# Last stage of an expert layer: six results per token added by halves into the base, four load buffers, shared work two pairs ahead

## The edit

The reduction over the six rows becomes four adds: rows 3 to 5 onto rows 0 to 2 in the load buffer, row 2 onto `base`, row 1 onto row 0, and row 0 onto `base`. The result stays in `base` and is stored from there, so `total` and its waits for finished stores are gone. GpSimd's adds for the patch rows have the same form. There are four load buffers, and a buffer is free once both of a pair's final adds are done. The shared work of pairs 3 and 4 is placed ahead of the loop, and in the loop the shared work runs five pairs ahead of the sum in place of three.

```diff
--- before.py
+++ after.py
@@ -1678,7 +1678,8 @@
 def combine(nc, es, sb, bank, a, out, v):
 
     base, results = v["base"], v["results"]
-    RING = 3
+    RING = 4
+    AHEAD = EARLY + 2
     with ExitStack() as local:
         def lsb(name, shape, dt=F32):
             return sb(name, shape, dt, local)
@@ -1687,23 +1688,21 @@
             return local.enter_context(nc.semaphore(name))
 
         got = lsb("got", [P, RING, 3, KE, D])
-        total = lsb("total", [P, RING, 3, D])
         shared = Shared(nc, sb, bank, local, v, "_late", EARLY)
         loaded = [sem(f"loaded{u}") for u in range(RING)]
-        sum_ready = sem("sum_ready5")
+        halves, thirds, pairs = sem("halves"), sem("thirds"), sem("pairs")
         total_ready = sem("total_ready")
         patch_sums = sem("patch_sums")
         patch_ready = sem("patch_ready")
-        out_done = [sem(f"out_done{u}") for u in range(RING)]
+        out_done = sem("out_done")
 
         def store(act, n):
-            u = n % RING
             act.wait_ge(total_ready, n + 1)
             act.wait_ge(patch_ready, n + 1)
             for w in range(2):
                 b = 2 * n + w
-                act.dma_start(out[b, NP_:L, :], total[:, u, w, :]).then_inc(out_done[u], 16)
-                act.dma_start(out[b, 0:NP_, :], total[w * NP_:(w + 1) * NP_, u, 2, :]).then_inc(out_done[u], 16)
+                act.dma_start(out[b, NP_:L, :], base[:, 3 * n + w, :]).then_inc(out_done, 16)
+                act.dma_start(out[b, 0:NP_, :], base[w * NP_:(w + 1) * NP_, 3 * n + 2, :]).then_inc(out_done, 16)
 
         with nc.Block() as block:
             @block.sync
@@ -1711,8 +1710,8 @@
                 for n in range(PAIRS):
                     u = n % RING
                     if n >= RING:
-                        sp.wait_ge(sum_ready, n - RING + 1)
-                        sp.wait_ge(patch_sums, 3 * (n - RING + 1))
+                        sp.wait_ge(total_ready, n - RING + 1)
+                        sp.wait_ge(patch_ready, n - RING + 1)
                     at = KE * 3 * P * n
                     sp.dma_start(got[:, u, 0:2, :, :], results[at:at + 2 * P * KE, :].rearrange("(t p k) d -> p t (k d)", t=2, k=KE)
                                  .rearrange("p t (k d) -> p t k d", k=KE)).then_inc(loaded[u], 16)
@@ -1726,53 +1725,55 @@
 
             @block.scalar
             def _(act):
+                for n in range(EARLY, AHEAD):
+                    shared.silu(act, n)
                 for n in range(PAIRS):
-                    if EARLY + n < PAIRS:
-                        shared.silu(act, EARLY + n)
+                    if AHEAD + n < PAIRS:
+                        shared.silu(act, AHEAD + n)
                     if n > 0:
                         store(act, n - 1)
                 store(act, PAIRS - 1)
-                for u in range(RING):
-                    act.wait_ge(out_done[u], 16 * 4 * len(range(u, PAIRS, RING)))
+                act.wait_ge(out_done, 16 * 4 * PAIRS)
 
             @block.gpsimd
             def _(po):
 
                 for n in range(PAIRS):
                     u = n % RING
-                    g, o = got[0:T2, u, 2, :, :], total[0:T2, u, 2, :]
+                    g, o = got[0:T2, u, 2, :, :], base[0:T2, 3 * n + 2, :]
                     po.wait_ge(loaded[u], 16 * 2 * (n // RING + 1))
                     po.tensor_tensor(g[:, 0:3, :], g[:, 0:3, :], g[:, 3:6, :], ALU.add).then_inc(patch_sums, 1)
-                    po.wait_ge(patch_sums, 3 * n + 1)
-                    if n >= RING:
-                        po.wait_ge(out_done[u], 16 * 4 * (n // RING))
-                    po.tensor_tensor(o, g[:, 0, :], g[:, 1, :], ALU.add).then_inc(patch_sums, 1)
-                    po.wait_ge(patch_sums, 3 * n + 2)
-                    po.tensor_tensor(o, o, g[:, 2, :], ALU.add).then_inc(patch_sums, 1)
-                    po.wait_ge(patch_sums, 3 * n + 3)
                     if EARLY <= n:
                         po.wait_ge(shared.added, 2 * (n - EARLY + 1))
-                    po.tensor_tensor(o, o, base[0:T2, 3 * n + 2, :], ALU.add).then_inc(patch_ready, 1)
+                    po.wait_ge(patch_sums, 3 * n + 1)
+                    po.tensor_tensor(o, o, g[:, 2, :], ALU.add).then_inc(patch_sums, 1)
+                    po.tensor_tensor(g[:, 0, :], g[:, 0, :], g[:, 1, :], ALU.add).then_inc(patch_sums, 1)
+                    po.wait_ge(patch_sums, 3 * n + 3)
+                    po.tensor_tensor(o, o, g[:, 0, :], ALU.add).then_inc(patch_ready, 1)
 
             @block.vector
             def _(ve):
 
+                for n in range(EARLY, AHEAD):
+                    shared.hidden(ve, n)
+                    shared.add(ve, n)
                 for n in range(PAIRS):
                     u = n % RING
-                    if EARLY + n < PAIRS:
-                        shared.hidden(ve, EARLY + n)
-                    if n >= RING:
-                        ve.wait_ge(out_done[u], 16 * 4 * (n // RING))
+                    g, o = got[:, u, 0:2, :, :], base[:, 3 * n:3 * n + 2, :]
+                    if AHEAD + n < PAIRS:
+                        shared.hidden(ve, AHEAD + n)
                     ve.wait_ge(loaded[u], 16 * 2 * (n // RING + 1))
-                    ve.tensor_reduce(total[:, u, 0:2, :], got[:, u, 0:2, :, :].rearrange("p t k d -> p t d k"), AX.X,
-                                     ALU.add).then_inc(sum_ready, 1)
+                    ve.tensor_tensor(g[:, :, 0:3, :], g[:, :, 0:3, :], g[:, :, 3:6, :], ALU.add).then_inc(halves, 1)
                     if n >= EARLY:
                         ve.wait_ge(shared.added, 2 * (n - EARLY + 1))
-                    ve.wait_ge(sum_ready, n + 1)
-                    ve.tensor_tensor(total[:, u, 0:2, :], total[:, u, 0:2, :], base[:, 3 * n:3 * n + 2, :],
-                                     ALU.add).then_inc(total_ready, 1)
-                    if EARLY + n < PAIRS:
-                        shared.add(ve, EARLY + n)
+                    ve.wait_ge(halves, n + 1)
+                    ve.tensor_tensor(o, o, g[:, :, 2, :], ALU.add).then_inc(thirds, 1)
+                    ve.tensor_tensor(g[:, :, 0, :], g[:, :, 0, :], g[:, :, 1, :], ALU.add).then_inc(pairs, 1)
+                    ve.wait_ge(thirds, n + 1)
+                    ve.wait_ge(pairs, n + 1)
+                    ve.tensor_tensor(o, o, g[:, :, 0, :], ALU.add).then_inc(total_ready, 1)
+                    if AHEAD + n < PAIRS:
+                        shared.add(ve, AHEAD + n)
 
 
 def kernel(**inputs):
```

## The program it belongs to

```python
def _L0_ffn_ref(hidden_states, Wr, sWg, sWu, sWd, Wg, Wu, Wd):   # E = 64, K = 6, NS = 2
    ...
    for e in range(NS):
        shared = shared + _swiglu_ffn(x, sWg[e], sWu[e], sWd[e])
    ...
    for e in range(E):
        routed = routed + _swiglu_ffn(x, Wg[e], Wu[e], Wd[e]) * gate[:, e:e + 1]
    out = (shared + routed + x).reshape(B, S, d)
    return out
h = h + _L0_ffn_ref(_layernorm(h, axis=-1), ...)
```

## Where the time went without the edit

| what | value |
|---|---|
| median of 3 runs | 809.72 us (809.3 to 811.62) |
| the profiled execution | 812.85 us, its span 811.0 us |
| busy over the span | PE 502.2, DVE 606.7, ACT 440.5, POOL 504.1 us |
| first load of the last stage issued | 768.07 us into the span |
| first reduction of the last stage starts | 774.83 us |
| last add of the last stage | starts at 807.38 us, 0.42 us long |

### Profiler output for the unedited kernel

The page is one execution under the profiler, slowest core; times in us unless marked ns, Lnnn a source line. Parts: engine busy times, 40 slices in busy tenths (PEclk is TensorE's granted clock), DMA queues, the critical chain, the costliest instruction groups (busy, mean ns, idle before and its releaser), DMA issues. The chain is left out here.

```text
span 811.0 us, 16783 instructions
## 1 busy us (share of the span) xinstructions
PE 502.2 (62%) x3126; PEld 405.9 (50%) x3127; DVE 606.7 (75%) x3138; ACT 440.5 (54%) x1464; POOL 504.1 (62%) x628
## 2 busy tenths in 40 slices
PE   6054667676655757556465646577777776876172
PEld 3044455555544535445443334576767666775051
DVE  2939999999999998999997334466757656656088
ACT  1046877878777787778685430345544544544010
POOL 1033323468788686887868677177777777777353
PEclk9566567756777767678865558799998999999597
DMA  5089900001010010100101172344444444443195
GB/s 193 0 325 258 184 2 1 1 21 36 23 45 31 20 42 14 46 29 20 43 24 52 47 260 66 96 133 119 140 130 131 139 120 130 130 130 91 38 286 167
DMA packets 59243, 76.23 MB, mean 94 GB/s; under 512 B 11417, under 2 KB 48802, under 8 KB 58306
## 3 DMA queue, kind: packets, MB, share of 16 engines
q1 hardware_dynamic: 42304, 49.37, 22.2%
q0 software_dynamic: 12096, 24.37, 8.8%
q10 hardware_dynamic: 4802, 2.06, 1.0%
HBM read 43.74 MB, written 32.01 MB: 93 GB/s over the span
## 5 line engine op out<-in xcount | busy, mean ns | idle before, releaser
L1493 POOL DMA_INDIRECT results<-y,dest x186 | 180.0, 968 | 73.8 <-issue 47.0
L511 PE MATMUL b_pt<-ident,e_all 128*82 128x128 f32 x168 | 61.3, 376 | 141.5 <-POOL e_all L877 141.5
L1184 POOL DMA_INDIRECT dispatch<-rec,rows_i x126 | 123.4, 979 | 38.7 <-issue 37.2
L1520 PE MATMUL b_gu<-xT,w_now 128*128 128x128 f32 x744 | 107.3, 291 | 14.3 <-DVE w_now L1608 13.8
L1570 ACT ACTIVATE y<-b_y,rec 128x128 f32<-128x128 f32 x186 | 58.5, 368 | 99.2 <-PE b_y L1530 72.3
L511 PEld LDWEIGHTS b_pt<-ident,e_all 128*82 128x82 f32 x168 | 26.9, 160 | 165.1 <-issue 157.9
L1520 PEld LDWEIGHTS b_gu<-xT,w_now 128*128 128x128 f32 x744 | 98.3, 206 | 16.8 <-issue 12.2
L967 DVE MATCH_REPLACE8 work<-top,work 128x164 f32<-128x164 f32 x336 | 101.7, 312 | 0.0
L877 POOL TENSOR_TENSOR e_all<-e_all,work 128x492 f32<-128x492 f32 x56 | 68.9, 1231 | 39.0 <-ACT e_all L752 38.3
L1624 DVE SCALAR_TENSOR_TENSOR chosen<-rec,before 128x64 f32<-128x64 f32 x186 | 40.5, 228 | 68.0 <-issue 45.0
L1530 PE MATMUL b_y<-w_d,hid 128*128 x372 | 65.5, 301 | 36.5 <-DVE hid L1613 26.6
(11 more groups left out here) (259 smaller groups left out, 1278.1 us busy)
## 6 DMA issues: line engine op xcount, KB each, us to landing
rec<-dispatch SPq DMA_DIRECT2D x186, 96.5 KB
w_gu<-in_w_gu SPq DMA_DIRECT2D x6, 1408.0 KB, 13.6
dispatch<-zeros SPq DMA_DIRECT2D x1, 6176.0 KB, 52.7
got<-results SPq DMA_DIRECT2D x8, 768.0 KB
w_d<-in_w_d SPq DMA_DIRECT2D x5, 704.0 KB, 8.5
results<-y,dest POOLq DMA_INDIRECT x186
dispatch<-rec,rows_i POOLq DMA_INDIRECT x126
patches<-in_patches SPq DMA_DIRECT2D x6, 288.0 KB, 6.2
```

What stands on the lines that cost most here:

```text
L511: pe.transpose(b_pt[0:HK, 0, t, :], pr[:, 0:HK], ident[:, :])
L1184: po.indirect_dma_start(self.dispatch, bass.IndirectOffsetOnAxis(rows[0:m, t, k:k + 1], 0), rec[0:m, t, :], None).then_inc(sent, 16)
L1493: po.indirect_dma_start(results, bass.IndirectOffsetOnAxis(dest[:, j, t:t + 1], 0), y[:, j, t, :], None).then_inc(stored[j], 16)
L1520: last = pe.matmul(b_gu[j % 3][:, half, t, :], w_now[:, j % 3, t, half * D:(half + 1) * D], xT[:, j, t, :], start=True, stop=True)
```

## Measured

The edit cost 0.62% of the run time.

| kernel | median | ratio to the kernel before, 95% interval |
|---|---|---|
| before | 809.51 us (6 runs) | 1 |
| changed | 814.33 us (6 runs) | 1.0062 [1.0043, 1.0081] |

A forecast was written before the change was run, and what follows sets the result against it. The prediction took the last stage to be held by VectorE, with the load queue and the shared experts' products also on its chain of waits. It summed 809.7 - 0.3 + 3.5 to 812.9 us, range 808 to 816.

The forecast's parts named there:

- The sum of one pair: VectorE in the last stage: large add 0.95 us, all four adds about 2.3 us, against about 3.25 us before.
- The shared chain: Last stage: five late shared pairs, period 4.93 us; two sums fit between links, last hidden product ends about 1.4 us earlier.
- The order by itself: End of the last stage: six sums remain where four did, ending at 807.5 us against 807.8 us before.
- The wait for GpSimd: Last stage's end: GpSimd's adds for pairs 5, 6 and 7 hold VectorE 1.0 to 1.5 us each, about +3.5 us.
- The strongest way to the other side: GpSimd's adds mostly fall into gaps and the shared chain tightens more than counted: about 807 us; faster had chance 0.15.
- The mechanism: VectorE's adds with two SBUF operands slow where they meet GpSimd's: 1.00 us against 0.42 alone; the reduction never showed this.
- the rest: Last stage without the waits for GpSimd: cheaper sums, shared chain and six remaining sums together, -0.3 us.

## Afterwards

### Why the prediction held, and where its terms were off

The forecast was 812.9 us, slower, within 808 to 816 us; measured were 814.33 us against 809.51 us, a ratio of 1.0062 [1.0043, 1.0081]. A second comparison, on another chip, gave 813.02 us against 812.46 us and a ratio of 1.0007 [0.9993, 1.0021], which can't be told from no change. "The stage" is the last stage, from its first gate product to the end of its last VectorE add; "the tail" is its part behind the last hidden product of the shared experts.

The main cause, stated outright: putting two more shared pairs ahead of the first sum leaves six sums of a pair's results, not four, behind the last hidden product (VectorE's product of the gate and up results), and the cheaper adds do not earn that back because they wait for GpSimd's adds. With the reduction kept and only the order changed, the last stage grew from 39.68 to 45.24 us (+5.56) and the kernel was at 1.0052 of its time. With that order, the halved adds in place of the reduction and GpSimd's adds cut to 4 of 128 columns, the stage was 39.19 us (-6.05). With GpSimd's adds whole, which is the changed kernel, it was 43.24 us (+4.05). These are three steps from one kernel to the other, so they sum to +3.56 us. With the halved adds kept and the shared work put back to three pairs ahead the kernel was at 0.9978 [0.9960, 0.9995], just faster than before. The four buffers came with the halved adds in all of these, and their part was not measured alone.

**The sum of one pair.** Forecast: 0.95 us for the large add and 2.3 us for all four, against 3.25 us for the reduction and its short add. With GpSimd's adds narrowed the four took 2.26 us and the large one 0.95 us. This was right. The Trainium skill, "VectorE: DVE Perf Modes", in its section on the TRN2 errata, gives (N+151)/0.96 ns for an fp32 add; by it the estimate for 768 elements is 957 ns and for 256 elements 424 ns. This case's traces agree, with means of 953 and 417 to 425 ns.

**The shared chain.** Forecast: the shared experts' products of the last five pairs follow each other at 4.93 us, only two sums fit between them, and the last hidden product ends 1.4 us earlier, as VectorE's first sum no longer holds up the second pair. The period was 4.93 to 4.96 us, from the first down product on, and two sums stood between. From TensorE's first down product (the last product of a pair's shared work) to the first sum of the tail it took 19.52 us in both traces of the changed kernel, against 20.96 us in the first trace of the kernel before: 1.4 us, as forecast. Against its second trace it is 0.6 us (20.12): there the first reduction began 0.8 us behind that product, and not 1.5 us. Measured from the start of the stage the gain was less steady: 25.06 and 25.30 us after, 26.21 and 25.89 us before. The first down product itself started 5.25 to 5.78 us into the stage in these four traces, as TensorE's clock stayed low for more or fewer of the first gate and up products (the fourth two took 0.77 us in one trace and 1.30 us in another). The order by itself was forecast to cancel the cheaper adds, 0.3 us in favour of the change. The stage with GpSimd's adds narrowed came to 39.19 against 39.68 us, 0.5 us in its favour.

**The wait for GpSimd.** Forecast: about 3.5 us, from the last three pairs, whose loads land in the tail, at 1.0 to 1.5 us each. Measured: 4.05 us, and the count of pairs was wrong. GpSimd's adds for the pair before those three (the fifth of eight) began at 789.70 us, 0.8 us before the tail, and met its first sum, so four pairs fell there. Against the same tail with narrow GpSimd adds, that first sum took 2.71 us in place of 2.19 us, which is 0.5 us more, and the five sums behind it took 14.94 us in place of 11.38 us, which is 3.56 us more. So the three pairs cost 1.2 us each, as forecast (3.53 us in the second trace of the changed kernel), and the term was half a microsecond too small for the pair that it left out. The strongest way to the other side, GpSimd's adds falling into gaps of VectorE's, did not come about: in the tail VectorE goes from add to add without a gap that a GpSimd add would fit in.

**The mechanism.** A short add before had taken 1.00 us beside GpSimd's add and 0.42 us alone. That one observation carried the forecast's sign, and it was a single add of a kernel in which reductions fill most of VectorE's time. It held: narrowing GpSimd's adds took 4.05 us off the changed kernel's stage, and narrowing three of the four took 0.55 us off the tail where VectorE reduces. The Trainium skill, "SBUF — State Buffer", section "Who interferes with whom", says that a VectorE instruction with two SBUF inputs contends with a GpSimd instruction that reads SBUF, that their shared ports are an exclusive lock for which the order of issue decides who blocks, and that `tensor_reduce` does not contend on trn2. The traces agree with all three: 1.57 us for a 0.95 us add, 0.98 us for a 0.45 us GpSimd add behind it, and 2757 against 2768 ns for the reduction with light and with whole GpSimd adds.

**The rest of the time.** The forecast's terms sum to +3.2 us (+3.5 for the waits, -0.3 for the rest), the stage gave +3.56 us (+4.05 and -0.49), and the kernel gave +4.8 us in one comparison and +0.6 us in the other. The mechanism is confirmed by the stage. That the first comparison of whole times also came near the forecast is partly luck: 1.3 us of its loss lie outside the stage, which no term foresaw, and the second comparison is 2.6 us under the forecast's sum. The part ahead of the stage, which no edit touched, ended between 763.9 and 768.6 us; the kernel before alone had 768.12 and 764.89 us. The loss of the stage is shown in each trace, and how much of it reaches the whole time is known to some 3 us. Why the two comparisons differ by more than their intervals is open. On the chip of the second one, the reduction with the new order and light GpSimd adds also showed about 2 us less than its stage lost, and no trace of the kernel before was taken there.

### What to carry to other kernels

When work is moved ahead of a stream of sums on an in-order engine, count how many sums are left behind the last link of the other chain; each one that no longer fits between its links is paid at the end in full. Before a reduction is replaced by adds of two SBUF operands, look at what GpSimd does in the same stretch: the adds were 0.9 to 1.0 us a pair cheaper alone, and lost 0.5 to 1.2 us for each pair of GpSimd's that they met. The two ideas of this change pull apart: the adds pay with the old order (0.9978), and the new order cost time with the reduction and with the adds.

### What the runs showed of the hardware that was not expected

- The waits go both ways and alternate. In the tail an add of VectorE of 0.42 us took 0.67 us again and again, and GpSimd's add of 72x128 elements took 0.63 us in place of 0.45 us. Even GpSimd's adds of 72x4 elements, 0.20 us alone, took up to 0.91 us when they began just behind the start of a large add of VectorE, and ended just behind its end.

The timeline of the run with narrow GpSimd adds (start us, length us):

```profile
779.10 0.97 DVE L1766 TENSOR_TENSOR got<-got 128x768 f32<-128x768 f32 x1
...
779.22 0.91 POOL L1750 TENSOR_TENSOR got<-got 72x4 f32<-72x4 f32 x1
```

- TensorE began the last stage at the low level of its clock (0.50 over the first 2 us) in all eight traces, after nearly 20 us in which it had done nothing. Two gate products of 128x328 took 1.30 to 1.43 us there, and 0.72 us later. How long that lasted differed: the first down product started 4.90 us into the stage in one execution and 5.78 us in another, and in one it still ran at a mean of 0.63 and took 2.93 us in place of 1.59 us.
- The part of the kernel that no edit touched ended between 763.9 and 768.6 us in eight traces, as much of a spread as the effect under study. The two latest were the two with the lowest granted clock over the first 200 us (0.68, against 0.70 to 0.73).
